# Moving normalisations and scales from VectorE to ScalarE and GpSimd, a later weight split and a shorter tile lag, in a two-layer attention and feed-forward kernel

## The edit

1. `layer_norm` and `next_apply` move from VectorE to ScalarE, as `Identity` with a pointer scale (rstd) and a pointer bias (-mean x rstd). GpSimd makes the bias and also adds eps: `power` and `power2` become three dependent steps instead of one.
2. `scales` moves to ScalarE, `suh` to GpSimd (tick 12); they get semaphores of their own.
3. In the expert steps `w_low` waits until VectorE has made `hl` of the step before.
4. The stages behind a tile of layer 1 follow a table `LAG`; for half A each is one or two ticks shorter, for half B as before. Half A has two ticks fewer: steps 20 and 21 keep one tick each.
5. `q_split` of layer 1 moves from the even to the odd tick on GpSimd, behind `xb`.
6. ScalarE's second `kh` copy moves behind the first value copies.

```diff
-          20: (((1, 11),), ((1, 12),)), 21: (((1, 13),), ((1, 14),)), 22: (((1, 15),), ((1, 16),))}
+          20: (((1, 11),), ()), 21: (((1, 12),), ()), 22: (((1, 13),), ((1, 14),))}
+LAG = {"y": (4, 5), "project": (5, 6), "residual": (6, 7), "apply": (7, 8), "turn": (7, 9), "split": (8, 10),
+       "logits": (8, 10)}
+def due(stage, h, i):
+    t, odd = divmod(i - LAG[stage][h], 2)
+    return [] if odd or not 0 <= t < HT else [h * HT + t]
...
             def power(a, t0, t1):
                 pool.wait_ge(a.var_ready, t1)
+                ops.tensor_scalar(ve[:, t0:t1].unsqueeze(2), mv[:, t0:t1, 1:2], EPS, None, ALU.add
+                                  ).then_inc(a.eps_ready, t1 - t0)
+                pool.wait_ge(a.eps_ready, t1)
                 ops.tensor_tensor(rstd[:, t0:t1], ve[:, t0:t1], neghalf[:, 0:t1 - t0], ALU.pow
-                                  ).then_inc(a.rstd_ready, t1 - t0)
+                                  ).then_inc(a.pow_ready, t1 - t0)
+                pool.wait_ge(a.pow_ready, t1)
+                for t in range(t0, t1):
+                    ops.tensor_scalar(nmr[:, t:t + 1], mv[:, t, 0:1], rstd[:, t:t + 1], -1.0, ALU.mult, ALU.mult
+                                      ).then_inc(a.rstd_ready, 1)
             def power2(a, t):
                 pool.wait_ge(a.var2_ready, t + 1)
-                ops.tensor_tensor(rstd2[:], ve2[:], neghalf[:, 0:1], ALU.pow).then_inc(a.rstd2_ready, 1)
+                if t:
+                    pool.wait_ge(a.xm_ready, t)
...
+                ops.tensor_scalar(ve2[:], mv2[:, 1:2], EPS, None, ALU.add).then_inc(a.eps2_ready, 1)
+                pool.wait_ge(a.eps2_ready, t + 1)
+                ops.tensor_tensor(rstd2[:], ve2[:], neghalf[:, 0:1], ALU.pow).then_inc(a.pow2_ready, 1)
+                pool.wait_ge(a.pow2_ready, t + 1)
+                ops.tensor_scalar(nmr2[:], mv2[:, 0:1], rstd2[:], -1.0, ALU.mult, ALU.mult
+                                  ).then_inc(a.rstd2_ready, 1)
             def tick0(n):
+                if n == 12:
+                    pool.wait_ge(scales_ready, 1)
+                    ops.tensor_tensor(suh[:], sgh[:], su[:], ALU.mult).then_inc(suh_ready, 1)
             def tick1(h, i):
-                if u == 1 and 0 <= t - 3 < HT:
-                    power2(a, t0 + t - 3)
-                if u == 0 and t + 2 < HT:
-                    q_split(a, t0 + t + 2)
+                for b in due("residual", h, i):
+                    power2(a, b)
                 if u == 0 and 0 <= t - 2 < HT:
...
+                if u == 1 and t + 2 < HT:
+                    q_split(a, t0 + t + 2)
                 if 0 <= m < 2 * MC:
+                    pool.wait_ge(F.h_split, s)
                     w_low(F0 + m)
...
+            def layer_norm(a, t):
+                act.wait_ge(a.rstd_ready, t + 1)
+                if t:
+                    act.wait_ge(a.q_split, t)
...
+                nc.scalar.activation(xn[:].rearrange("p (g h d) -> p h g d", g=G, d=a.d),
+                                     x[:, t, :].rearrange("p (h g d) -> p h g d", g=G, d=a.d), ACT.Identity,
+                                     bias=nmr[:, t:t + 1], scale=rstd[:, t:t + 1]).then_inc(a.xn_ready, 1)
+            def next_apply(a, t):
+                act.wait_ge(a.rstd2_ready, t + 1)
+                if t:
+                    act.wait_ge(a.xt_done, t)
...
+                nc.scalar.activation(xm[:], x[:, t, :], ACT.Identity, bias=nmr2[:], scale=rstd2[:]
+                                     ).then_inc(a.xm_ready, 1)
+            def scales():
+                act.wait_ge(w_const, 16 * 7)
+                act.wait_ge(tanh_ready, 1)
+                copy(sgh[:], sg[:], 0.5).then_inc(scales_ready, 1)
+                copy(sdt[:], sd[:], tg[:, 2:3]).then_inc(sdt_ready, 1)
+                copy(bcb[:], bcb[:], tg[:, 1:2]).then_inc(bcb_ready, 1)
             def tick0(n):
...
+                if u == 0 and 0 <= t - 2 < TT:
+                    next_apply(a, t - 2)
+                if u == 3 and t + 2 < TT:
+                    layer_norm(a, t + 2)
+                if n == 10:
+                    scales()
             def tick1(h, i):
+                for b in due("apply", h, i):
+                    next_apply(a, b)
+                if u == 0 and t + 2 < HT:
+                    layer_norm(a, t0 + t + 2)
             copy(kh[:, 0:4], ctx_k[:, 0:4]).then_inc(kh_ready, 1)
-            act.wait_ge(k_loaded[1], 32)
-            copy(kh[:, 4:BATCH], ctx_k[:, 4:BATCH]).then_inc(kh_ready, 1)
+            layer_norm(A[0], 0)
+            layer_norm(A[0], 1)
             q_copy(A[0], 0)
...
             values(A[0])
+            act.wait_ge(k_loaded[1], 32)
+            copy(kh[:, 4:BATCH], ctx_k[:, 4:BATCH]).then_inc(kh_ready, 1)
             for n in range(1, ALONE + 1):
...
+                if s + 2 in START:
+                    layer_norm(A[1], START[s + 2] * HT)
                 if s + 1 in START:
+                    layer_norm(A[1], START[s + 1] * HT + 1)
                     q_copy(A[1], START[s + 1] * HT)
...
-                pe.wait_ge(a.yts_ready, min(t + 3, end))
+                pe.wait_ge(a.yts_ready, min(t + 2 + t // HT, end))
```

More of the change, by code:

```diff
@@ L322, in build @@
         rstd = sb("rstd", [P, TT])
+        nmr = sb("nmr", [P, TT])
         xn = sb("xn", [P, DM])
@@ L677, in tick1 @@
                     q_copy(a, t0 + t + 1)
[L678 to L681, removed]
+                for b in due("project", h, i):
+                    yt_copy(b)
+                for b in due("split", h, i):
+                    x_high(a, b)
                 if 0 <= i - 1 < 2 * HT:
@@ L776, in ln_stats @@
                 for t in range(t0, t1):
[L777 to L782, removed]
[L783 to L790 removed]
+                    ops.bn_aggr(mv[:, t, :], stats[:, t, :]).then_inc(a.var_ready, 1)
             def maximum(a, n):
@@ L889, in tick1 @@
                     done = maximum(a, n)
-                if u == 1 and 0 <= t - 3 < HT:
-                    residual(t0 + t - 3)
+                for b in due("residual", h, i):
+                    residual(b)
                 if 0 <= i - 3 < 2 * HT:
                     normalise(a, (n - 3) // 2, (n - 3) % 2)
-                if u == 1 and 0 <= t - 3 < HT:
-                    next_stats(a, t0 + t - 3)
-                if u == 0 and 0 <= t - 4 < HT:
-                    next_apply(a, t0 + t - 4)
-                if u == 0 and 0 <= t - 5 < HT:
-                    x_low(a, t0 + t - 5)
+                for b in due("residual", h, i):
+                    next_stats(a, b)
+                for b in due("split", h, i):
+                    x_low(a, b)
                 if i < 2 * HT:
                     shift(a, n, done)
-                if u == 0 and t + 2 < HT:
-                    layer_norm(a, t0 + t + 2)
             def tick(k, n):
                 tick0(n) if k == 0 else tick1(k - 1, n)
-            def scales():
-                dve.wait_ge(w_const, 16 * 7)
-                dve.wait_ge(tanh_ready, 1)
-                ops.tensor_scalar(sgh[:], sg[:], 0.5, None, ALU.mult).then_inc(scales_ready, 1)
-                ops.scalar_tensor_tensor(suh[:], sg[:], 0.5, su[:], ALU.mult, ALU.mult).then_inc(scales_ready, 1)
-                ops.tensor_scalar(sdt[:], sd[:], tg[:, 2:3], None, ALU.mult).then_inc(scales_ready, 1)
-                ops.tensor_scalar(bcb[:], bcb[:], tg[:, 1:2], None, ALU.mult).then_inc(bcb_ready, 1)
-                dve.wait_ge(scales_ready, 3)
-                ops.tensor_copy(idle[:], one[:]).then_inc(scales_ready, 1)
             def gate(s):
@@ L1191, in tick1 @@
                     q_transposes(a, t0 + t + 1)
-                if u == 0 and 0 <= t - 5 < HT:
-                    logits(t0 + t - 5)
-                if u == 0 and 0 <= t - 3 < HT:
-                    project(t0 + t - 3)
-                if h == 1 and u == 1 and 0 <= t - 2 < HT:
-                    y_transposes(t0 + t - 2)
-                if u == 1 and 0 <= t - 4 < HT:
-                    x_transposes(a, t0 + t - 4)
+                for b in due("logits", h, i):
+                    logits(b)
+                for b in due("project", h, i):
+                    project(b)
+                if h == 1:
+                    for b in due("y", h, i):
+                        y_transposes(b)
+                for b in due("turn", h, i):
+                    x_transposes(a, b)
                 if i + 1 < 2 * HT:
@@ L1205, in tick1 @@
                     p_transposes(a, n)
-                if h == 0 and u == 1 and 0 <= t - 2 < HT:
-                    y_transposes(t0 + t - 2)
+                if h == 0:
+                    for b in due("y", h, i):
+                        y_transposes(b)
             def tick(k, n):
```

49 lines of the change are left out of this document (19 added, 30 removed).

## What the kernel has to compute

```
x = x + tanh(g_xattn[0]) * attention0(layernorm(x), ctx, ctx)       # 32 query heads, 8 key heads
x = x + tanh(g_ffn[0])   * swiglu(layernorm(x))                     # 256 -> 704 -> 256, integer weights times scales
x = x + tanh(g_xattn[1]) * (attention1(layernorm(x), ctx, ctx) @ Wc.T + bc)   # 16 query heads, 4 key heads
x = x + tanh(g_ffn[1])   * experts(layernorm(x))                    # 32 experts of 96, softmax over the best 8
layernorm(x) = (x - mean) / sqrt(var + 1e-5)
```

## The kernel as it stood

| | |
|---|---|
| time, median of 3 runs | 448.58 us (448.51 to 449.25) |
| the profiled execution's own time | 451.37 us |
| its span, first to last instruction | 449.6 us |
| mean granted clock of TensorE | 0.974 |
| PE busy | 397.8 us, 88% |
| DVE busy | 329.9 us, 73% |
| ACT busy | 209.5 us, 47% |
| POOL busy | 203.0 us, 45% |
| HBM | 24.10 MB read, 56 GB/s over the span |

### Profiler output for the unedited kernel

One profiled execution on the slowest core, in us unless ns is written; L12 is line 12 of the kernel. 1 busy time (PEld: TensorE's weight loads), 2 busy tenths in 40 slices (PEclk: granted clock), 3 DMA queues, 4 the chain that ended last, 5 costly groups with the idle time before them and its releaser, 6 DMA issues.

```text
span 449.6 us, 6661 instructions
## 1 busy us (share of the span) xinstructions
PE 397.8 (88%) x2248; PEld 337.2 (75%) x2248; DVE 329.9 (73%) x667; ACT 209.5 (47%) x411; POOL 203.0 (45%) x174
## 2 busy tenths in 40 slices
PE   0797788899987987879989989999999999999994
PEld 0586788888887887767768777887777777787773
DVE  6599788877778886667778786777866666666664
ACT  2575575555545542334555453334445354444421
POOL 6988775332145531234378322445433434434310
PEclk9999699998999998889999999999999999999998
DMA  6921111000000000121132202223223242332101
GB/s 167 196 67 38 35 37 36 1 2 1 0 1 2 0 2 0 37 70 36 35 105 66 83 30 70 71 70 106 72 71 99 76 153 71 106 85 91 37 0 47
DMA packets 14339, 25.58 MB, mean 57 GB/s; under 512 B 4513, under 2 KB 7201, under 8 KB 14305
## 3 DMA queue, kind: packets, MB, share of 16 engines
q1 hardware_dynamic: 14304, 25.15, 19.4%
HBM read 24.10 MB, written 1.05 MB: 56 GB/s over the span
## 4 chain that ended last, share of the span: by engine, by line
PE 67%; DVE 22%; issue 4%; ACT 3%; POOL 2%; DMA 1%; SPq 0%; DVEq 0%; POOLq 0%; ACTq 0%
PE bank L1213 17%; PE bank L1215 15%; PE bank L1214 15%; PE bank L1114 5%; DVE dt_ L803 4%; PE bank L1075 4%; PE bank L1095 2%; DVE mx L795 2%; DVE hl L944 2%; DVE xm L846 2%; PE bank L1137 2%; DVE yt L820 2%; PE bank L1055 2%; PE bank L1300 2%; PE bank L1170 1%
## 5 line engine op out<-in xcount | busy, mean ns | idle before, releaser
L490 POOL TENSOR_TENSOR wl<-wraw,wh 128x768 fp32r<-128x768 f32 x48 | 88.7, 1851 | 87.9 <-ACT wh L586 87.8
L1213 PE MATMUL bank<-xh,wh 128*128 128x512 f32 (+1 forms) x288 | 110.3, 383 | 4.7 <-DVE t_t L921 3.0
L1214 PE MATMUL bank<-xl,wh 128*128 128x512 f32 (+1 forms) x288 | 103.5, 359 | 0.0
L1215 PE MATMUL bank<-xh,wl 128*128 128x512 f32 (+1 forms) x288 | 103.4, 359 | 0.0
L586 ACT ACTIVATE hh<-h_t 128x512 fp32r<-128x512 f32 (+1 forms) x72 | 40.3, 560 | 106.9 <-DVE h_t L939 85.5
L944 DVE TENSOR_TENSOR hl<-h_t,hh 128x512 fp32r<-128x512 f32 (+1 forms) x72 | 51.4, 714 | 22.6 <-ACT hh L586 22.6
L1213 PEld LDWEIGHTS bank<-xh,wh 128*128 128x128 f32 x288 | 55.7, 193 | 13.0 <-issue 3.2
L1213 PE MATMUL bank<-hh,wh 128*128 128x512 f32 (+1 forms) x144 | 54.3, 377 | 10.3 <-DVE hl L944 5.2
L1215 PEld LDWEIGHTS bank<-xh,wl 128*128 128x128 f32 x288 | 55.6, 193 | 8.0
L1214 PEld LDWEIGHTS bank<-xl,wh 128*128 128x128 f32 x288 | 55.9, 194 | 7.0
L921 DVE SCALAR_TENSOR_TENSOR t_t<-s_t,bank 128x512 f32<-128x512 f32 (+1 forms) x72 | 42.8, 594 | 23.4 <-ACT s_t L695 23.2
(11 more groups left out here) (104 smaller groups left out, 645.5 us busy)
## 6 DMA issues: line engine op xcount, KB each, us to landing
wraw<-w SPq DMA_DIRECT2D x54, 384.0 KB, 3.1
out<-x SPq DMA_DIRECT2D x8, 128.0 KB, 2.3
x<-x_in SPq DMA_DIRECT2D x1, 768.0 KB, 5.4
ctx_v<-ctx_in SPq DMA_DIRECT2D x2, 256.0 KB, 6.7
ctx_k<-ctx_t SPq DMA_DIRECT2D x2, 192.0 KB, 3.5
x<-x_in SPq DMA_DIRECT2D x1, 256.0 KB, 3.0
wc<-wc_t SPq DMA_DIRECT2D x1, 256.0 KB, 4.1
ot<-sel_in SPq DMA_DIRECT2D x1, 256.0 KB, 5.4
```

Of the source, the lines that this page charges most:

```text
L490: ops.tensor_tensor(wl[:, slot, :], src, wh[:, slot, :].bitcast(F32), ALU.subtract).then_inc(F.w_split, 1)
L1213: nc.tensor.matmul(o, wh[:, slot, w_sl], rh, start=first, stop=False, skip_group_check=reopened)
L1214: nc.tensor.matmul(o, wh[:, slot, w_sl], rl, start=False, stop=False, skip_group_check=reopened)
L1215: return nc.tensor.matmul(o, wl[:, slot, w_sl], rh, start=False, stop=stop, skip_group_check=reopened)
```

## A guess before measuring

It took VectorE to bound the ticks alone, TensorE from 330 us on. Gains of 1.6 (A with B), 2.0, 3.4 and 3.1 made 10.1 us: median 448.58 to 438.5 us, range 433.0 to 445.5.

## On the chip

New time over old: 0.9872, so faster.

The changed kernel takes 443.09 us in the median of 4 runs (441.95 to 444.57), the kernel before on the same chip 448.54 us (447.18 to 449.25). The ratio is 0.9872, with a 95% interval of 0.9826 to 0.9917: 1.3% faster. On a second chip it was 443.74 us of 6 runs against 449.23 us of 11, ratio 0.9884 (0.9846 to 0.9922). The sign was right and the time lies in the range of 433.0 to 445.5 us, but the gain is 5.5 us where the forecast said 10.1.

The account below looks back on a forecast made before the run.

Parts of the forecast that it names:

- D: Half A of the second layer: fewer waits behind xl and hl, less low clock; 3.4 us gained, bounds 1.5 and 5.
- E: From 198 us: moved query split 1.7 us, weight split waiting for hl 1.4; 3.1 us gained, bounds 1.5 and 3.5.
- the tick rate ahead of the first feed-forward: Sign of being wrong: a tick rate before 59 us that hasn't moved.
- A: The opening: moved kh copy, normalisation on ScalarE and small GpSimd steps cost 1.4 us, all on the path.
- B: Layer 0's ticks alone, 24.26 to 58.98 us: GpSimd becomes the bound at 31.7 of 34.7 us; 3.0 us gained.
- C: Layer 0 beside the first feed-forward, 59 to 139 us: shorter TensorE waits; net 2.0 us gained, bounds 0 and 4.4.
- the low clock at 188 to 192 us: Low clock after stalls around 185 us, costing 1.6 us; half, 0.8 us, counted as gained in D.
- Rival 2: ScalarE hands the gain back, as normalisations waiting on GpSimd hold up its queue; 443.5 us, chance 0.22.
- rival 3: Ticks alone: GpSimd's small steps make the kernel slower from 1.13 us each; 450.7 us at 1.3, chance 0.06.
- rival 1: GpSimd does not bound and the backlog goes fully; gains of 15.4 us, 433.2 us, chance 0.17.
- rival 4: Identity on ScalarE needs another function table; reloads for 32 normalisations cost over 41 us, chance 0.01.

Follow-up runs that it names:

- run 2: The changed kernel with GpSimd's residual add moved ahead of the key part; 440.72 us, ratio 0.9826 to the kernel before.
- run 9: The changed kernel with eps back on VectorE, residual add ahead of the key part, second kh copy back in place; 436.38 us, ratio 0.9731.
- run 8: The kernel before with only the weight split's wait for hl and the query split in the odd tick; 441.86 us, ratio 0.9856.
- run 10: The changed kernel with the three repairs of run 9 and half A's former lags and ticks; 435.76 us, ratio 0.9714.
- Run 4: The changed kernel with the lags and ticks of half A as in the kernel before; 442.32 us, ratio 0.9853.
- run 5: The changed kernel without the weight split's wait for hl; 444.9 us, ratio 0.9881 to the kernel before.
- run 6: The changed kernel with layer 1's query split back in the even tick; 445.92 us, ratio 0.9924 to the kernel before.
- run 12: The kernel before, unchanged, run again for a second trace; 449.11 us.
- run 11: The changed kernel with one more dependent small step, result unused, in each GpSimd group; 447.91 us, ratio 0.9952 to the kernel before.

## Looking back

### Why the prediction was right or wrong

The sign and the range held, but not because the sum was right: of its first 3.6 us nothing came, D gave about half, E gave more than forecast. That 443 us lies inside 433.0 to 445.5 owes as much to the width of the range as to the mechanism. One of the prediction's own signs of being wrong came true: the tick rate ahead of the first feed-forward didn't get better.

**A, the opening: mechanism right, size near.** The second exponential came 1.1 us later (18.7 against 17.6) for 1.4 forecast. With the kh copy back it was 0.6 earlier than after. The first eps step on GpSimd, on two columns, took 1.08 us, above the 0.5 us that the prediction named as a sign of being wrong; the steps in the ticks were short.

**B, the ticks alone: the step that failed.** I wrote that GpSimd's load of 31.7 us in 34.7 sets the stage and took the difference, 3.0 us, as gained, 1.6 with A. The load was right (31.09 busy), and the group cost was only a bit low (0.34 us a step for 0.28). But a load is a bound only for an engine that never waits and whose results may come any time; VectorE, the bound before, was itself busy for only 30.93 us of 34.72, while the sum allowed GpSimd no gap at all. I had named the order ("its residual add feeds VectorE's statistics one tick later") and then not priced it. VectorE waited 7.2 us for three adds (5.9 in the second trace); with the reordering alone it was 2.9. In place of 1.6 gained at the first tanh, 3 us were lost (cleared 56.5 to 59.8 and 59.3).

**C, layer 0 beside the feed-forward: size near, mechanism half shown.** Cleared it gained 3.0 to 3.3 us (73.7 to 70.7 and 70.4) for 2.0 forecast. TensorE's waits between the tanh of step 0 and that of step 14, in the trace of after:

```profile
PE bank L1250 <- DVE x L996: 3.6, 2, 2.2
PE bank L1250 <- DVE t_t L961: 3.2, 4, 1.6
```

The 1.8 us behind pt of the earlier trace rows are gone; the 3.0 us behind t_t are not. What gave the rest stays open. It is not the late first tanh caught up again, though that one was late by ScalarE's queue, behind a dt that waited for the add: in runs 2 and 9, where the first tanh came 2.5 and 3.3 us earlier (cleared), the part is as short (70.7 and 70.1 us), and in run 8, with the normalisations on VectorE, it is 73.9. What stands is A, B and C together: 3.6 us forecast, 0 measured (-0.3 and 0.5), and 4.1 and 5.5 with B's list repaired (runs 9 and 10). The wait for the query split grew as said, 2.3 to 2.9 us; it lies behind the tanh of step 14 and counts in the next part.

**D, half A: gain right in part, one of its two reasons wrong.** About 2 us for 3.4. For the wait behind xl I had given two reasons, the shorter lag and that xm is no longer a VectorE step that waits for wl. Run 4 takes the lag away and loses nothing, so the lag is not the cause. The collision of xm with the first weight split is. Two things end it, and each suffices: run 8 keeps xm on VectorE and has the new wait (58.8 us cleared), run 5 has xm on ScalarE and no wait (58.2 us, with the short lag). The new wait I had priced for the time behind 198 us only. Behind hl TensorE waited 1.1 us for 2.1 before, but behind `add_quarter` 2.0 for 1.6 and behind the router 1.9 for 1.7.

**E, from 198 us: right in sum, its parts not.** 3.1 forecast; 4.3 measured from step 24 on, 3.4 of them in run 8. The query split is worth 2 us for 1.7 (run 6), the wait 0.4 to 0.6 for 1.4 (run 5), as hl's stretching was mostly hidden. Taken out one by one these are some 2.5 of 4.3; both were not taken out together. The rest lies mostly between the tanhs of steps 32 and 36: 28.5 us before, and 26.7 to 26.9 in the changed kernel and in runs 5, 6 and 8. The two waits for hl of the earlier trace rows are gone in all four, so neither edit alone decides there. That wl doesn't collide with the steps that read PSUM, as the prediction took from the earlier trace rows and the Trainium skill, GPSIMD Engine Reference, Specifications, held: in the trace of after, where wl starts behind hl, the product with up(s) that reads the bank keeps its mean of 691 ns over 48 steps.

**The clock.** Of the low clock at 188 to 192 us I took half as gained. It wasn't: both traces of the changed kernel have a low stretch there, from 190 and 192 us on. The prediction also put low clock down to a hole ahead of it, if not to every hole; runs 8 and 12 and the two traces of the changed kernel speak against a fixed tie. At the same mean clock the gain is 5 to 6 us, so it isn't made by the clock.

**The rivals.** Rival 2 foretold 443.5 us, nearly what was measured, but not by its mechanism: ScalarE had no idle time ahead of xm, and of the 6.4 us ahead of xn 4.0 lie in the opening. It was GpSimd's order that handed the gain back, at a step price (0.34 us) far below the 1.13 at which rival 3 turns the sign. Rivals 1 and 4 are out.

### What to carry to other kernels

When work moves to an engine that works through a list, price its latest result that somebody waits for, not its load: here VectorE waited 6 to 7 us for results of an engine that was itself 10 to 15% idle, and putting one add ahead of a long step that nobody needed soon brought 3 us back without any work less. Undo the parts of a change one by one even when it is faster: two of six edits held about as much as the whole, and with three repairs of the others the gain was 14 us in the medians (to 435.8), some 10 to 12 of them at the same clock (an estimate from single executions). A gain that two edits both secure doesn't show when one of them is taken out; take out both. Where single executions carry several us of low clock in changing places, compare medians, or better executions at the same mean clock, and traces only after the clock has been taken out.

### What the runs showed of the hardware that was not expected

- One and the same program met the low clock (0.57 in the mean of 4 us, mostly the 1.2 GHz level) from 61 to 65 us in one execution and from 104 to 108 us in another. Over all 14 traces the clock sum went from 3.4 us (runs 9 and 10) to 15.3 us (run 11). From step 29 to the last tanh, with TensorE busy for 205.0 us of 207.1 in the trace of after, it was 0.0 in every trace.
- A one-column tensor_scalar on GpSimd takes 0.21 to 0.27 us and 0.29 to 0.32 from its start to that of a dependent step, and the power step 0.57 (0.67 to the next start). The first of them in the kernel were longer: 1.08 us for eps and 1.47 us for the power, on two columns. So three dependent steps cost 1.20 us where VectorE does the eps step in 0.15.
- A one-source step of VectorE from SBUF to SBUF takes 0.42 us alone and 2.03 us beside a GpSimd step of 1.81 us; a ScalarE step of the same shape takes 593 ns in the mean, and all 16 xm lie between 583 and 605 ns, with GpSimd busy beside them or not.
